# Graph blocks on two batches: the second batch's first projection by three one-pass products, a reordered head, and a last product in two halves

### What is the reference?

```python
# ctx_4096: (2, 512, 512) "xyz", x: (2, 256, 512) "points", side: (2, 256, 256), K = 8
def layer(xyz, points, w):
    sq = sum(xyz * xyz, axis=1)
    d2 = sq[:, :, None] + sq[:, None, :] - 2 * einsum('bdn,bdm->bnm', xyz, xyz)
    idx = top_k(-d2, 8)                       # 8 nearest of 512, per point
    for i in range(4):
        p = leaky_relu(points, 0.01)
        c = einsum('oi,bin->bon', w_center[i], p)
        gn = einsum('oi,bikn->bokn', w_neighbor[i], gather(p, idx))
        points = (c + gn.sum(axis=2)) / 9 + points
    return points
x = layer(ctx_4096, x, side, side)            # w_center and w_neighbor are both the side input,
x = layer(ctx_4096, x, side, side)            # and its two matrices are the only ones in use
```

### What was edited?

In step 0 the first batch is still projected in float32. The second batch is projected as in later steps: ScalarE makes p_slope, p_hi and a scaled p_hi_up, VectorE p_up, GpSimd p_neg_lo and p_mid. The products go to banks 6 and 7 and to the banks of the second batch's points, so that batch is seeded only once its projection is joined. GpSimd and ScalarE make W's parts one matrix at a time, GpSimd those of the first matrix after p's parts, and those of the second after the first batch's identity is added. VectorE takes the half norms before the first leaky relu, and TensorE spreads them one Gram tile later. In every step, the second batch's projection starts the second half's hi product before it waits for the last low part. The last mix of the last step is in two halves of 256 columns: the first adds onto points and is copied by ScalarE, the second starts from zero in another bank and is added to a copy of the old points by VectorE; each has its own store. The zeros tile is 128 columns wide and read as a broadcast.

```diff
-        first_proj_ps = [[bank[4], bank[5]], [bank[6], bank[7]]]
+        first_proj_ps = [bank[4], bank[5]]
+        first_main_ps = [bank[6], bank[7]]
         main_ps = [bank[4], bank[5]]
         mid_ps = [bank[6], bank[7]]
 
...
+        parts_of_last = (slice(0, N // 2), slice(N // 2, N))
+        old_points = sb("old_points", [P, N // 2], F32)
+        last_ps = [points[1][1][:, parts_of_last[0]], mid_ps[1][:, parts_of_last[1]]]
...
-            for b in range(B):
-                for t in range(CT):
-                    sp.wait_ge(out_copied[b], t + 1)
-                    sp.dma_start(out[b, rows(t), :], x_sb[b][:, t, :]).then_inc(out_stored, 16)
-            sp.wait_ge(out_stored, 16 * B * CT)
+            for b, t in ((0, 0), (0, 1), (1, 0)):
+                sp.wait_ge(out_copied[b], t + 1)
+                sp.dma_start(out[b, rows(t), :], x_sb[b][:, t, :]).then_inc(out_stored, 16)
+            for k, columns in enumerate(parts_of_last):
+                sp.wait_ge(last_copied[k], 1)
+                sp.dma_start(out[1, rows(1), columns], x_sb[1][:, 1, columns]).then_inc(out_stored, 16)
+            sp.wait_ge(out_stored, 16 * (B * CT + 1))
...
-            pool.wait_ge(w_hi_ready, W_COUNT)
-            pool.wait_ge(w_ninth_ready, W_COUNT)
-            for s in range(W_COUNT):
-                nc.gpsimd.tensor_tensor(w_neg_lo[:, s, :, :], w_hi[:, s, :, :].bitcast(F32), w_ninth[:, s, :, :],
-                                        ALU.subtract).then_inc(w_neg_lo_ready, 1)
-            pool.wait_ge(w_hi_eps_ready, W_COUNT)
-            pool.wait_ge(w_neg_lo_ready, W_COUNT)
-            for s in range(W_COUNT):
-                nc.gpsimd.tensor_tensor(w_mid[:, s, :, :], w_hi_eps[:, s, :, :], w_neg_lo[:, s, :, :].bitcast(F32),
-                                        ALU.add).then_inc(w_mid_ready, 1)
+            for t in range(CT):
+
+                pool.wait_ge(p_hi_up_ready, t + 1)
+                nc.gpsimd.tensor_tensor(p_neg_lo[1][:, t, :], p_hi_up[:, t, :], p_up[1][:, t, :],
+                                        ALU.subtract).then_inc(p_neg_lo_ready[1], 1)
+                p_mid_tile(1, t, 0)
+            w_neg_lo_part(0)
+            w_mid_part(0)
             add_self(0)
+            w_neg_lo_part(1)
+            w_mid_part(1)
             add_self(1)
...
-                elif t == 0:
-                    act.wait_ge(diag_keys_made[1], NT)
                 else:
-                    act.wait_ge(keys_made[1], 1)
+                    act.wait_ge(proj_ready[1], t + 1)
                 act.wait_ge(x_loaded[b], 16)
                 nc.scalar.copy(points[b][t][:, :], x_sb[b][:, t, :]).then_inc(seeded[b], 1)
...
+            def first_slope(t):
+
+                act.wait_ge(x_loaded[1], 16)
+                nc.scalar.mul(p_slope[1][:, t, :], x_sb[1][:, t, :], UP * SLOPE).then_inc(slope_ready[1], 1)
+
+            def first_p_hi_up(t):
+                act.wait_ge(p_hi_ready[1], t + 1)
+                nc.scalar.mul(p_hi_up[:, t, :], p_hi[1][:, t, :].bitcast(F32), UP).then_inc(p_hi_up_ready, 1)
+
+            def w_hi_part(s):
+                nc.scalar.mul(w_hi[:, s, :, :], w_sb[:, s, :, :], SHRINK / (NEIGHBOURS + 1)).then_inc(w_hi_ready, 1)
+
+            def w_hi_eps_part(s):
+                act.wait_ge(w_hi_ready, s + 1)
+                nc.scalar.mul(w_hi_eps[:, s, :, :], w_hi[:, s, :, :].bitcast(F32), EPS).then_inc(w_hi_eps_ready, 1)
 
...
             copy_norm_row(0)
+            for t in range(CT):
+                first_slope(t)
             act.wait_ge(w_loaded, 16 * W_COUNT)
-            for s in range(W_COUNT):
-                ninth(s)
-            for s in range(W_COUNT):
-                nc.scalar.mul(w_hi[:, s, :, :], w_sb[:, s, :, :], SHRINK / (NEIGHBOURS + 1)).then_inc(w_hi_ready, 1)
-            for r in range(1, NT):
-                copy_keyT(0, r)
-            act.wait_ge(w_hi_ready, W_COUNT)
-            for s in range(W_COUNT):
-                nc.scalar.mul(w_hi_eps[:, s, :, :], w_hi[:, s, :, :].bitcast(F32), EPS).then_inc(w_hi_eps_ready, 1)
+            ninth(0)
+            w_hi_part(0)
+            for t in range(CT):
+                p_hi_tile(1, t, 0)
+            copy_keyT(0, 1)
+            for t in range(CT):
+                first_p_hi_up(t)
+            w_hi_eps_part(0)
+            copy_keyT(0, 2)
+            copy_keyT(0, 3)
+            ninth(1)
+            w_hi_part(1)
+            w_hi_eps_part(1)
             act.wait_ge(consts_ready, 3)
             make_near(0, 0)
             make_near(0, 1)
             copy_norm_row(1)
             make_near(0, 2)
             make_near(0, 3)
-            copy_keyT(1, 1)
-            seed(1, 0)
-            seed(1, 1)
-            copy_keyT(1, 2)
-            copy_keyT(1, 3)
-            first_split_hi(0, 0)
+            for r in range(1, NT):
+                copy_keyT(1, r)
+            first_split_hi(0)
             seed(0, 1)
             seed(0, 0)
             make_near(1, 0)
-            first_split_hi(0, 1)
+            first_split_hi(1)
             make_near(1, 1)
-            first_split_hi(1, 0)
+            for h in range(2):
+                scale_main(1, h, 0, first_main_ps)
             make_near(1, 2)
+            split_hi(1, 0, 0)
+            split_hi(1, 1, 0)
             make_near(1, 3)
-            first_split_hi(1, 1)
+            for t in range(CT):
+                seed(1, t)
             with act.Fori(1, STEPS) as s:
                 step(s)
-            for b in range(B):
-                for t in range(CT):
-                    act.wait_ge(mixed[b], (STEPS - 1) * CT + t + 1)
-                    nc.scalar.copy(x_sb[b][:, t, :], points[b][t][:, :]).then_inc(out_copied[b], 1)
+            nc.scalar.copy(old_points[:, :], points[1][1][:, parts_of_last[1]]).then_inc(old_copied, 1)
+            for b, t in ((0, 0), (0, 1), (1, 0)):
+                act.wait_ge(mixed[b], (STEPS - 1) * CT + t + 1)
+                nc.scalar.copy(x_sb[b][:, t, :], points[b][t][:, :]).then_inc(out_copied[b], 1)
+            act.wait_ge(last_mixed[0], 1)
+            nc.scalar.copy(x_sb[1][:, 1, parts_of_last[0]], last_ps[0]).then_inc(last_copied[0], 1)
...
+            def first_p_up(t):
+                dve.wait_ge(slope_ready[1], t + 1)
+                nc.vector.scalar_tensor_tensor(
+                    out=p_up[1][:, t, :], in0=x_sb[1][:, t, :], scalar=UP, in1=p_slope[1][:, t, :],
+                    op0=ALU.mult, op1=ALU.max).then_inc(p_up_ready[1], 1)
...
-            first_p(0)
             half_norms(0)
-            first_p(1)
+            for t in range(CT):
+                first_p(t)
             diag_keys(0)
             right_keys(0, 0)
+            for t in range(CT):
+                first_p_up(t)
             nearest(0, 0)
             right_keys(0, 1)
             right_keys(0, 2)
...
-            first_split_lo(0, 0)
             nearest(1, 3)
-            first_split_lo(0, 1)
-            first_split_lo(1, 0)
-            first_split_lo(1, 1)
+            for h in range(2):
+                first_split_lo(h)
+            for h in range(2):
+                join(1, h, 0, points[1])
+            for h in range(2):
+                split_lo(1, h, 0)
...
+            dve.wait_ge(old_copied, 1)
+            dve.wait_ge(last_mixed[1], 1)
+            nc.vector.tensor_tensor(x_sb[1][:, 1, parts_of_last[1]], last_ps[1], old_points[:, :],
+                                    ALU.add).then_inc(last_copied[1], 1)
...
+            def project(b, s, w, main_ps=main_ps, mid_ps=mid_ps, first=False):
+                def main(h, t, part, weight):
...
+                else:
+
+                    if not first:
+                        pe.wait_ge(main_up_ready[0], nth(0, s, 0))
+                    pe.wait_ge(p_hi_ready[1], nth(1, s, 0))
+                    main(0, 0, p_hi, w_hi)
+                    pe.wait_ge(p_neg_lo_ready[1], nth(1, s, 0))
+                    main(0, 0, p_neg_lo, w_neg_lo)
+                    pe.wait_ge(p_hi_ready[1], nth(1, s, 1))
+                    main(0, 1, p_hi, w_hi)
+                    if not first:
+                        pe.wait_ge(main_up_ready[0], nth(0, s, 1))
+                    main(1, 0, p_hi, w_hi)
+                    pe.wait_ge(p_neg_lo_ready[1], nth(1, s, 1))
+                    main(0, 1, p_neg_lo, w_neg_lo).then_inc(main_done[1], 1)
+                    main(1, 0, p_neg_lo, w_neg_lo)
+                    main(1, 1, p_hi, w_hi)
+                    main(1, 1, p_neg_lo, w_neg_lo).then_inc(main_done[1], 1)
+                    pe.wait_ge(p_mid_ready[1], nth(1, s, 0))
+                    for h in range(2):
+                        if not first:
+                            pe.wait_ge(proj_ready[0], nth(0, s, h))
+                        mid(h, 0)
+                    pe.wait_ge(p_mid_ready[1], nth(1, s, 1))
+                    for h in range(2):
+                        mid(h, 1).then_inc(mid_done[1], 1)
...
+            def last_mix(k):
+
+                for h in range(2):
```

(172 more changed lines are left out.)

13 lines of the change are left out of this document (7 added, 6 removed).

### What did one profiled run look like?

The page is one execution under the profiler, slowest core; times in us unless marked ns, Lnnn a source line. Parts: engine busy times, 40 slices in busy tenths (PEclk is TensorE's granted clock), DMA queues, the critical chain, the costliest instruction groups (busy, mean ns, idle before and its releaser), DMA issues.

```text
span 135.3 us, 2156 instructions
## 1 busy us (share of the span) xinstructions
PE 129.9 (96%) x761; PEld 113.4 (84%) x761; DVE 94.0 (69%) x175; ACT 81.7 (60%) x147; POOL 45.6 (34%) x47
## 2 busy tenths in 40 slices
PE   6997999999999999999999999999999999999990
PEld 1965996888889988998898899889988998899880
DVE  0049979995476975797579767967795789559700
ACT  3005375597647775685668476846675676667531
POOL 2000729103165307520760157025603650374000
PEclk9999999999999999999999999999999999999999
DMA  4997042233000000000000000000000000000034
GB/s 140 279 388 278 2 82 54 45 71 64 0 0 5 0 0 0 0 0 0 0 0 0 0 0 0 5 0 0 0 0 0 0 0 0 0 0 0 26 131 155
DMA packets 7173, 5.83 MB, mean 43 GB/s; under 512 B 4608, under 2 KB 5120, under 8 KB 7168
## 3 DMA queue, kind: packets, MB, share of 16 engines
q1 hardware_dynamic: 7168, 5.77, 14.1%
HBM read 3.67 MB, written 1.05 MB: 35 GB/s over the span
## 4 chain that ended last, share of the span: by engine, by line
PE 90%; DMA 4%; SPq 1%; DVE 1%; issue 1%; ACT 0%
PE bank L534 38%; PE bank L498 10%; PE bank L509 10%; PE bank L493 10%; PE bank L454 7%; PE bank L522 5%; PE bank L478 5%; DMA x_sb<-in_x_dram 4%; PE bank L448 3%; SPq L156 1%; PE bank L471 1%; PE bank L463 1%; DVE on_diagonal L326 1%; DVE p_up L350 1%; ACT x_sb L318 0%
## 5 line engine op out<-in xcount | busy, mean ns | idle before, releaser
L180 POOL TENSOR_TENSOR p_mid<-p_hi,p_neg_lo 128x512 fp32r<-128x512 f32 x28 | 36.3, 1298 | 52.8 <-DVE p_neg_lo L381 52.8
L534 PE MATMUL bank<-near,proj_hi 128*128 128x512 f32 x112 | 34.6, 390 | 0.0
L534 PE MATMUL bank<-near,proj_lo 128*128 128x512 f32 x112 | 34.5, 389 | 0.0
L381 DVE SCALAR_TENSOR_TENSOR p_neg_lo<-p_hi,p_up 128x512 fp32r<-128x512 f32 x28 | 19.4, 693 | 19.6 <-ACT p_hi L252 19.6
L252 ACT ACTIVATE p_hi<-p_up 128x512 fp32r<-128x512 f32 x28 | 17.7, 632 | 20.8 <-DVE p_up L374 20.8
L534 PEld LDWEIGHTS bank<-near,proj_lo 128*128 128x128 f32 x112 | 21.0, 188 | 4.5
L534 PEld LDWEIGHTS bank<-near,proj_hi 128*128 128x128 f32 x112 | 20.6, 188 | 3.9
L498 PE MATMUL bank<-w_neg_lo,p_neg_lo 128*128 128x256 f32 x112 | 23.2, 289 | 0.0
L493 PE MATMUL bank<-w_hi,p_hi 128*128 128x256 f32 x112 | 22.5, 282 | 0.0
L261 ACT CAST proj_hi<-xyz_sb 128x512 fp32r<-128x512 f32 x28 | 17.0, 622 | 8.8 <-DVE xyz_sb L389 8.8
L374 DVE SCALAR_TENSOR_TENSOR p_up<-bank,p_slope 128x512 f32<-128x512 f32 x28 | 19.2, 684 | 0.3 <-ACT p_slope L248 0.3
(11 more groups left out here) (42 smaller groups left out, 100.4 us busy)
## 6 DMA issues: line engine op xcount, KB each, us to landing
xyz_sb<-in_ctx_dram SPq DMA_DIRECT2D x8, 256.0 KB, 5.9
x_sb<-in_x_dram SPq DMA_DIRECT2D x2, 512.0 KB, 6.5
out_dram<-x_sb SPq DMA_DIRECT2D x4, 256.0 KB, 2.0
w_sb<-in_fside_BxSxS_dram SPq DMA_DIRECT2D x2, 256.0 KB, 6.9
markedT<-marked SPq DMA_TRANSPOSE x8, 2.4
```

Of the source, the lines that this page charges most:

```text
L180: nc.gpsimd.tensor_tensor(p_mid[b][:, t, :], p_hi[b][:, t, :].bitcast(F32), p_neg_lo[b][:, t, :].bitcast(F32), ALU.add).then_inc(p_mid_rea ...
L381: nc.vector.scalar_tensor_tensor(out=p_neg_lo[b][:, t, :], in0=p_hi[b][:, t, :].bitcast(F32), scalar=UP, in1=p_up[b][:, t, :], op0=ALU.mul ...
L534: mm = nc.tensor.matmul(points[b][o][:, :], part[:, m, rows(o)], near[b][:, m, :], start=False, stop=(h == 1 and part is proj_lo[b] and i ...
```

### How fast was the old version?

| what | value |
|---|---|
| device time, median of 3 runs | 136.96 us |
| the profiled execution's own time, and its span | 137.12 us, 135.3 us |
| busy: PE, DVE, ACT, POOL | 129.9, 94.0, 81.7, 45.6 us |
| granted TensorE clock, all slices | 1.00 |
| PE share of the chain that ended last | 90% |
| chain, one step: 8 one-pass middle matmuls; 32 mix matmuls | 0.96 us; 7.28 us |
| chain, a pair of one-pass projection matmuls | 0.24 us |
| chain, 28 float32 instructions of step 0's projection | 6.05 us |
| starts of the four-mix block in successive steps | 46.16, 59.30, 72.43 us |

### Faster or slower?

Slower: a run takes 0.51% more time than it did.

The changed kernel took 137.44 us (median of 20 runs, 136.48 to 138.16) against 136.80 (20 runs, 136.21 to 139.09). The ratio is 1.0051, 95% interval 1.0032 to 1.0071: slower by about 0.7 us, not faster by 0.4.

The account below looks back on a forecast made before the run. TensorE, holding 90% of the chain, was taken to bound the kernel. The terms were summed as 136.96 + 0.7 - 0.6 - 0.3, or 136.7, and put at 136.6 us, range 135.3 to 137.9.

Parts of the forecast that it names:

- The reordered head gives back what it wins.: Head: 1.08 us of idle goes, but TensorE should stand for the second key tile for what it had won.
- ScalarE's first p_slope comes 1.2 us later, TensorE waits 1.2 us more, and step 1's mixes come 0.7 later.: End of step 0: p_slope moves from 34.99 to near 36.2 us; step 1's mixes start 0.7 us later, 0.5 us included.
- the 0.5 us by which TensorE begins to mix sooner: Head: second batch's first projection falls from 3.46 to 2.88 us, so the first mix starts 0.5 us earlier.
- The new order of the products hides 0.1 us in each of six steps, -0.6.: Later steps: the new order hides the slow third pair of the second batch's first half, six times 0.1 us.
- the 0.35 us piece: Later steps: the third pair of the second batch's first half, said to take 0.35 us instead of 0.24.
- The tail saves 0.3 us.: Tail: last mix grows 0.1 us, the 0.58 us copy becomes an addition near 0.38, the store halves: -0.3.

Follow-up runs that it names:

- a second comparison: The changed kernel run again with no edit, against the kernel before: 137.63 us, ratio 1.0085 (1.0048 to 1.0122).

### Why was the prediction wrong?

Forecast was 136.6 us, 0.4 below the median of before that was known then; measured were 137.44 against 136.80. The time lies in the range, and the direction is wrong.

Times within a trace are counted here from the first 384-column Gram product ("first Gram product"), since the first loads land at different times in different executions. The "mixes" are the 32 mix products of a step. Each step rebuilds four p tiles one after the other: ScalarE makes p_slope, VectorE p_up, ScalarE p_hi, VectorE p_neg_lo (the low part), and GpSimd p_mid from them.

**The main cause** is that the one-pass projection moved TensorE's saving behind a later ScalarE. With it, ScalarE can start the first p_slope of step 1 only after it has split the joined projection, made the last near tile and seeded the second batch: 27.60 us after the first Gram product, where it was 26.54. A serial chain of four p tiles, some 2 us each, hangs on that p_slope, and TensorE waits for it. With the float32 projection put back alone, the kernel took 136.69 us instead of 137.63 beside it, and step 1's mixes came 0.67 us sooner. With one of the two seeds moved from ScalarE to VectorE, p_slope came 0.50 us sooner and the mixes 0.51.

- *The reordered head gives back what it wins.* Right. The 1.08 us of idle before the spread of the half norms went, and TensorE then stood 0.68 us for the second key tile; the transposes of that tile came 8.06 us after the first Gram product, before 8.12. TensorE was ready for the first mix 0.4 us sooner (24.23 us after the first Gram product against 24.67), where I said 0.5 with the cheaper projection. Not foreseen was the later spread of the second batch's half norms: VectorE waited 0.67 us for it, and with that spread alone put back the mixes of step 1 came 0.20 us sooner.
- *ScalarE's first p_slope comes 1.2 us later, TensorE waits 1.2 us more, and step 1's mixes come 0.7 later.* The mechanism and the sizes are right: 1.06, 1.2 and 0.79, the last the same in a second pair of traces (38.50 and 38.51 us to the mixes, 37.71 and 37.74 before). The way from the first number to the last is partly luck. The prediction took off the 0.5 us by which TensorE begins to mix sooner, but a TensorE that waits for the chain gains nothing by coming sooner. The last low part of step 1 came 1.04 us later. What brought the mixes forward again by 0.25 was the new order of the products: they start 2.92 us after the last low part starts, and 3.17 before.
- *The new order of the products hides 0.1 us in each of six steps, -0.6.* This is the step that failed, and it turned the sign. From the mixes of step 1 to those of the last step there were 78.80 us before and 78.78 after. I took the 0.35 us piece, which is the second batch's last low part (the fourth pair, and not the third), for a local stall on TensorE. It was where TensorE stood for VectorE, whose round through a step is longer than TensorE's: the joins and low parts of both projections and the four serial p tiles take 13.13 us, with 0.70 us of waiting for ScalarE's p_hi in each tile, and TensorE's own work takes 13.03. No product of TensorE lies on that round, so their order cannot shorten it; it can only bring the mixes nearer to the last low part, once. That is the 0.25 us that is already in the 0.79 above. With the float32 projection back, TensorE reached step 1 a quarter microsecond in hand and ran two steps at 13.03 us, while VectorE's last low part came every 13.12 and 13.13 us all the same; when TensorE had caught up, its steps took 13.13 again. With the middle products half by half again, TensorE stood for GpSimd's last p_mid in place of the last low part, and the period stayed 13.12 to 13.15 us. No run made VectorE's round shorter; what that would give is not shown.
- *The tail saves 0.3 us.* Right in size: 0.29, and all of it from the store. The last VectorE addition took 0.42 us against a copy of 0.58, but the last mix 1.92 against 1.82, and the addition began 0.09 us after it and not 0.02. So the last instruction ended 7.90 us after the last step's mixes began, in both kernels. From there to the end of the span it was 2.15 us with the half-size store, and 2.44 before.

The prediction's own terms add up to 136.76 and not 136.7, which is no part of the miss. The sum with the failed term at what it measured, 0.02, is 0.79 - 0.02 - 0.29 = +0.48 us. The 20 and 20 runs give +0.70, with an interval of 0.44 to 0.97, which holds it; a second comparison gave +0.7 to +1.7, which does not. With the float32 projection put back, the two stretches sum to 0.41 us less than before the change, and the medians agree. So a few tenths may lie outside the stretches compared, ahead of the first Gram product, whose start varied from 7.37 to 8.62 us in six traces of the changed kernel and its variants, and was 8.45 and 8.65 in two of before. One possibility is that the kernel before, whose half norms stood behind the load of x (landed about when the Gram products of the diagonal were done, in both traces), gains in executions where x lands sooner. No trace shows such an execution, and this stays open.

### What carries over to other kernels?

A small wait that returns in every step on the busiest engine may be the sign that another engine's round through the step is a little longer. Read that engine's own period, from one of its instructions to the same one a step later, and the waits on its round. If none of them is for the busiest engine, reordering the busiest engine's work moves the wait and can save one shift in the whole run, not one in each step. Here the chain that ended last was 90% TensorE, and the period was VectorE's. When work moves to a cheaper form with more steps on other engines, ask which engine starts the next stage's serial chain, and what has been queued in front of that start.

### What did the runs show of the hardware?

- The start of the first Gram product varied by 1.3 us (7.37 to 8.65 in eight traces) between single executions of nearly the same head, more than the whole effect of the change. Distances from a fixed point within the trace repeated within 0.03 us for the same kernel (38.50 and 38.51; 37.71 and 37.74), so they could part effects of 0.2 us that the medians of 6 to 10 runs could not.
- GpSimd took 1.30 us for an addition of two 128x512 float32 tiles where VectorE took 0.68 for an addition or subtraction of that size. With the middle products half by half, TensorE stood about 0.1 us in each step for the last of these additions.
